# Scores of two key blocks joined by a copy and a predicated copy before one minimum, in place of a masked multiply and two folds

### Which function is being tuned?

```python
def reference(hidden, W_pack, W_o, conv_k, conv_v, router_w, w1, w2, w3):
    def attention(hidden):                       # 16 heads, 8 key/value heads, head size 128
        qkv = hidden @ W_pack
        q, k, v = split(qkv)
        q, k = rope(q), rope(k)
        k, v = causal_conv2(k, conv_k), causal_conv2(v, conv_v)
        scores = einsum("bqhd,bkhd->bhqk", q, k) / sqrt(128)
        mask = (j <= i) & (i - j < 128)
        probs = softmax(where(mask, scores, finfo.min))
        return einsum("bhqk,bkhd->bqhd", probs, v).reshape(b, s, 2048) @ W_o

    def mixture(x):                              # 8 experts, the best 4 of a token, normalised
        gates = top_4(softmax(x @ router_w))
        h1 = silu(einsum("th,ehi->eti", x, w1))
        h2 = silu(einsum("eti,eij->etj", h1, w2))
        return einsum("eth,te->th", einsum("etj,ejh->eth", h2, w3), gates)

    xn = layernorm(x)                            # x is 1 x 1024 x 256, fp32
    return x + attention(xn) + mixture(xn)
```

### What does the change do?

VectorE no longer multiplies the scores by a mask. For i > 0, ScalarE copies the scores of the block before (columns 0 to 127 of each head) from PSUM to `st`, and VectorE then overwrites `st`, where the own block is open, by a predicated copy of the own block's scores. One `tensor_reduce` takes the minimum of both heads. For i = 0 one addition of the mask writes both heads. The factor -SCALE moves out of the fold into the taps of the key convolution, multiplied once at the start. The next unit's scores wait for the join instead of the minimum. ScalarE's copy stands ahead of `high_unit(units[0])` in a step, or earlier in the last four units' steps. The loop over g is written out on every engine.

```diff
--- before.py
+++ after.py
@@ -37,6 +37,7 @@
 
 F32 = mybir.dt.float32
 F32R = mybir.dt.float32r
+U32 = mybir.dt.uint32
 ALU = mybir.AluOpType
 ACT = mybir.ActivationFunctionType
 AX_X = mybir.AxisListType.X
@@ -56,10 +57,9 @@
 GROUP = HEADS // KV_HEADS
 UNITS = KV_HEADS * TILES
 SCALE = 1.0 / float(np.sqrt(np.float32(HEAD_DIM)))
-MASKED = -1.0e30
+MASKED = 1.0e30
 X_LOADS = 4
 WARM_UP = 22
-HUGE = 3.0e38
 
 
 K_SLOT, Q0_SLOT, Q1_SLOT, V_SLOT = range(4)
@@ -131,7 +131,7 @@
         xn_lo = sb("xn_lo", [P, KC, TOKENS], F32R)
         cos_sb = sb("cos_sb", [P, TOKENS])
         sin_sb = sb("sin_sb", [P, TOKENS])
-        open_sb = sb("open_sb", [P, 2 * P])
+        own_side = sb("own_side", [P, P])
         first_mask = sb("first_mask", [P, P])
         key_sides = sb("key_sides", [P, 2, P])
         ident = sb("ident", [P, P])
@@ -170,7 +170,6 @@
         rot_sin = sb("rot_sin", [P, HALF])
         tap = sb("tap", [P, HALF])
         mixed = sb("mixed", [P, HALF])
-        fenced = sb("fenced", [P, GROUP, 2 * P])
         st = sb("st", [P, 4, GROUP * P])
         low = sb("low", [P, 4, 2])
         total = sb("total", [P, 4, 2])
@@ -245,7 +244,8 @@
         vt_mm = sem("vt_mm")
         vhi_done, vlo_done = sem("vhi_done"), sem("vlo_done")
 
-        s_mm, fenced_done, low_done, exp_done = sem("s_mm"), sem("fenced_done"), sem("low_done"), sem("exp_done")
+        s_mm, before_copied, joined = sem("s_mm"), sem("before_copied"), sem("joined")
+        low_done, exp_done, taps_scaled = sem("low_done"), sem("exp_done"), sem("taps_scaled")
         recip_done, norm_done = sem("recip_done"), sem("norm_done")
         pt_mm, unfolded, pthi_done, ptlo_done = sem("pt_mm"), sem("unfolded"), sem("pthi_done"), sem("ptlo_done")
         o_mm, ohi_done, olo_done = sem("o_mm"), sem("ohi_done"), sem("olo_done")
@@ -371,13 +371,7 @@
 
             for i in range(1, TILES):
                 step(-1, i)
-            for i in range(TILES):
-                step(0, i)
-
-            with eng.Fori(1, KV_HEADS - 2) as g:
-                for i in range(TILES):
-                    step(g, i)
-            for g in (KV_HEADS - 2, KV_HEADS - 1):
+            for g in range(KV_HEADS):
                 for i in range(TILES):
                     step(g, i)
             for i in range(4):
@@ -440,7 +434,7 @@
                 flat = taps.rearrange("(a g) c -> a (g c)", a=1)
                 sp.dma_start(conv[:, n * 2 * KV_HEADS:(n + 1) * 2 * KV_HEADS],
                              flat.to_broadcast([P, 2 * KV_HEADS])).then_inc(const_in, 16)
-            sp.dma_start(open_sb[:, :], window).then_inc(const_in, 16)
+            sp.dma_start(own_side[:, :], window).then_inc(const_in, 16)
             sp.dma_start(first_mask[:, :], mask).then_inc(const_in, 16)
             sp.dma_start(key_sides[:, :, :], sides).then_inc(const_in, 16)
             sp.dma_start(before[:, :], before_c).then_inc(const_in, 16)
@@ -463,8 +457,7 @@
                 sp.wait_ge(w3lo_done, 2 * e)
                 load_expert(w3_raw, w3_v, e, w3_in)
 
-            reload(1)
-            with sp.Fori(2, KV_HEADS) as e:
+            for e in range(1, KV_HEADS):
                 reload(e)
             sp.wait_ge(wolo_done, KV_HEADS - 1)
             load_wo(KV_HEADS - 1)
@@ -531,7 +524,7 @@
 
                 half = i * P // HALF
                 wait(pe, lo_done, rope_no(g, 6 if half else 2) + 1)
-                wait(pe, low_done, u)
+                wait(pe, joined, u)
                 for h in range(GROUP):
                     qs = slice(h * TOKENS + i * P, h * TOKENS + (i + 1) * P)
                     ks = slice(i * P, (i + 2) * P)
@@ -794,6 +787,15 @@
                 ts = slice(half * TILES // 2, (half + 1) * TILES // 2)
                 nc.scalar.copy(v_hi[:, ts, :].rearrange("p t d -> p (t d)"), pt_ps[:, :]).then_inc(vhi_done, 1)
 
+            def copy_before(g, i, u):
+
+                if i:
+                    wait(act, s_mm, u + 1)
+                    wait(act, pt_mm, u - 3)
+                    slot = st[:, i % 4, :].rearrange("p (h c) -> p h c", h=GROUP)
+                    both = s_ps[:, :].rearrange("p (h c) -> p h c", h=GROUP)
+                    nc.scalar.copy(slot, both[:, :, 0:P]).then_inc(before_copied, 1)
+
             def exponentials(i, u):
                 wait(act, low_done, u + 1)
                 for h in range(GROUP):
@@ -818,6 +820,8 @@
             def key_tap(g, p):
 
                 half = PARTS[p][1]
+                if is_number(g) and g == 0 and half == 0:
+                    act.wait_ge(taps_scaled, 1)
                 nc.scalar.activation(tap[:, :], k_raw[:, 1 + half * HALF:1 + (half + 1) * HALF], ACT.Copy,
                                      scale=conv[:, bass.ds(2 * g + 1, 1)]).then_inc(tap_done, 1)
 
@@ -847,6 +851,9 @@
                     take(pg, p)
                 for unit in deferred(g, i):
                     high_unit(unit)
+                g2, i2, u2 = unit_at(g, i, 2)
+                if unit_exists(u2) and drained(g, i):
+                    copy_before(g2, i2, u2)
                 for unit in to_split(g, i):
                     high_probs(*unit)
                 if keys:
@@ -861,6 +868,9 @@
                         nc.scalar.copy(logits_t[:, half, :], lt_ps[half][0:EXPERTS, :]).then_inc(lt_done, 1)
                 if units[0]:
                     tanh(units[0])
+                if unit_exists(u2) and not drained(g, i):
+                    copy_before(g2, i2, u2)
+                if units[0]:
                     high_unit(units[0])
                 if lead_in(g) and i == 4:
 
@@ -872,7 +882,6 @@
                     high_values(g, 1)
                 if units[1]:
                     tanh(units[1])
-                g2, i2, u2 = unit_at(g, i, 2)
                 if unit_exists(u2):
                     exponentials(i2, u2)
                 if units[1]:
@@ -968,6 +977,8 @@
                                         ALU.subtract).then_inc(shifted, 2)
 
             dve.wait_ge(const_in, 16 * 8)
+            nc.vector.tensor_scalar(conv[:, 0:2 * KV_HEADS], conv[:, 0:2 * KV_HEADS], -SCALE, None,
+                                    ALU.mult).then_inc(taps_scaled, 1)
 
 
             pairs = "p t (i j) -> p t i j"
@@ -1015,34 +1026,27 @@
                 wait(dve, y_done, tiles_before(g, i))
                 nc.vector.tensor_tensor(acc[:, j, :], acc[:, j, :], wo_ps[:, 0:HIDDEN], ALU.add).then_inc(acc_done, 1)
 
-            def fence(g, i, u):
+            def join(g, i, u):
 
 
                 wait(dve, s_mm, u + 1)
+                slot = st[:, i % 4, :].rearrange("p (h c) -> p h c", h=GROUP)
+                own = s_ps[:, :].rearrange("p (h c) -> p h c", h=GROUP)[:, :, P:2 * P]
                 if i:
-                    shape = [P, GROUP, 2 * P]
-                    both = s_ps[:, :].rearrange("p (h c) -> p h c", h=GROUP)
-                    nc.vector.tensor_tensor(fenced[:, :, :], both, open_sb[:, :].unsqueeze(1).to_broadcast(shape),
-                                            ALU.mult).then_inc(fenced_done, 1)
-
-            def fold_waits(g, i, u):
-
-
-                if i:
-                    wait(dve, fenced_done, (TILES - 1) * g + i)
-                wait(dve, pt_mm, u - 3)
-
-            def fold(i, u):
-
-
-                for h in range(GROUP):
-                    if i:
-                        a, b = fenced[:, h, 0:P], fenced[:, h, P:2 * P]
-                    else:
-                        a, b = s_ps[:, (2 * h + 1) * P:(2 * h + 2) * P], first_mask[:, :]
-                    last = nc.vector.tensor_tensor_reduce(st[:, i % 4, h * P:(h + 1) * P], a, b, -SCALE, HUGE,
-                                                          ALU.add, ALU.min, low[:, i % 4, h:h + 1])
-                last.then_inc(low_done, 1)
+                    wait(dve, before_copied, (TILES - 1) * g + i)
+                    side = own_side[:, :].bitcast(U32).unsqueeze(1).to_broadcast([P, GROUP, P])
+                    nc.vector.copy_predicated(slot, side, own).then_inc(joined, 1)
+                else:
+                    wait(dve, pt_mm, u - 3)
+                    nc.vector.tensor_tensor(slot, own, first_mask[:, :].unsqueeze(1).to_broadcast([P, GROUP, P]),
+                                            ALU.add).then_inc(joined, 1)
+
+            def lowest(i, u):
+
+
+                wait(dve, joined, u + 1)
+                slot = st[:, i % 4, :].rearrange("p (h c) -> p h c", h=GROUP)
+                nc.vector.tensor_reduce(low[:, i % 4, :], slot, AX_X, ALU.min).then_inc(low_done, 1)
 
             def by_cos(g, p):
                 slot, half = PARTS[p]
@@ -1079,6 +1083,8 @@
                 wait(dve, tap_done, kv_no(g, p) + 1)
                 if slot == K_SLOT:
                     src, at = k_raw, 2 * g
+                    if is_number(g) and g == 0 and half == 0:
+                        dve.wait_ge(taps_scaled, 1)
                     wait(dve, vt_mm, 2 * g + half)
                 else:
```

(7 more changed lines are left out.)

### What did one profiled run look like?

One profiled execution on the slowest core, in us unless ns is written; L12 is line 12 of the kernel. 1 busy time (PEld: TensorE's weight loads), 2 busy tenths in 40 slices (PEclk: granted clock), 3 DMA queues, 4 the chain that ended last, 5 costly groups with the idle time before them and its releaser, 6 DMA issues.

```text
span 706.1 us, 12384 instructions
## 1 busy us (share of the span) xinstructions
PE 641.3 (91%) x3704; PEld 552.8 (78%) x3704; DVE 568.7 (81%) x1089; ACT 401.4 (57%) x900; POOL 478.5 (68%) x396
## 2 busy tenths in 40 slices
PE   6899899998899988999889999899989999999976
PEld 6578787886788867788777977779778887888875
DVE  6677788888888778887888778888888888888775
ACT  3857556646557555564736656465555656655531
POOL 3676677676677668668586667667667686865643
PEclk9999999999999999999999999999999999999989
DMA  7320101001110011001110010100101000000001
GB/s 248 121 90 1 60 17 60 31 29 48 55 33 5 30 45 59 30 0 37 38 59 30 0 59 15 59 30 0 59 15 59 30 0 16 1 0 2 0 1 60
DMA packets 23165, 27.03 MB, mean 38 GB/s; under 512 B 1888, under 2 KB 16736, under 8 KB 23136
## 3 DMA queue, kind: packets, MB, share of 16 engines
q1 hardware_dynamic: 23136, 26.67, 11.2%
HBM read 25.62 MB, written 1.05 MB: 38 GB/s over the span
## 4 chain that ended last, share of the span: by engine, by line
DVE 48%; issue 20%; ACT 16%; PE 10%; DVEq 2%; POOL 1%; ACTq 1%; DMA 1%; SPq 0%; POOLq 0%
DVE st L1043 12%; DVE h_lo L1121 6%; ACT unit_sb L829 5%; DVE fenced L1025 5%; DVE pt L1103 5%; DVE unit_sb L1112 4%; ACT st L801 4%; DVE mixed L1086 3%; DVE rot L1074 3%; DVE acc L1130 2%; DVE ot_hi L1004 2%; DVE rot L1055 2%; PE h_ps L649 2%; DVEq L93 2%; ACT q_hi L788 1%
## 5 line engine op out<-in xcount | busy, mean ns | idle before, releaser
L801 ACT ACTIVATE st<-st,low 128x128 f32<-128x128 f32 x128 | 50.3, 395 | 172.3 <-DVE low L1043 172.3
L1112 DVE SCALAR_TENSOR_TENSOR unit_sb<-unit_sb,h_ps 128x512 f32<-128x512 f32 x128 | 87.5, 684 | 66.0 <-ACT unit_sb L829 66.0
L836 ACT CAST h_hi<-unit_sb 128x512 fp32r<-128x512 f32 x128 | 79.5, 621 | 71.7 <-DVE unit_sb L1112 70.2
L1267 POOL TENSOR_TENSOR h_lo<-unit_sb,h_hi 128x512 fp32r<-128x512 f32 x64 | 92.4, 1444 | 40.7 <-ACT h_hi L836 40.7
L622 PE MATMUL h_ps<-h_hi,w_hi 128*128 128x512 f32 x256 | 102.8, 401 | 12.9 <-DVE acc L1130 9.5
L1253 POOL TENSOR_TENSOR st<-st,recip 128x256 f32<-128x256 f32 x64 | 44.1, 690 | 92.0 <-DVE recip L1060 91.8
L1259 POOL TENSOR_TENSOR pt_lo<-pt,pt_hi 128x512 fp32r<-128x512 f32 (+1 forms) x62 | 77.5, 1249 | 42.4 <-ACT pt_hi L810 42.4
L623 PE MATMUL h_ps<-h_lo,w_hi 128*128 128x512 f32 x256 | 101.4, 396 | 0.0
L624 PE MATMUL h_ps<-h_hi,w_lo 128*128 128x512 f32 x256 | 101.2, 395 | 0.0
L1219 POOL TENSOR_TENSOR w_lo<-w_raw,w_hi 128x512 fp32r<-128x512 f32 x64 | 95.5, 1508 | 1.6 <-ACT w_hi L729 1.1
L1043 DVE CUSTOM_DVE_ANT_0 st<-fenced 128x128 f32<-128x128 f32 x112 | 93.1, 865 | 0.1
(11 more groups left out here) (156 smaller groups left out, 1930.0 us busy)
## 6 DMA issues: line engine op xcount, KB each, us to landing
w_raw<-in_L_ffn_w SPq DMA_DIRECT2D x16, 512.0 KB, 3.2
w_raw<-in_L_ffn_w SPq DMA_DIRECT2D x8, 1024.0 KB, 5.0
wa_raw<-in_L_attn_W_pack SPq DMA_DIRECT2D x16, 128.0 KB, 2.4
wa_raw<-in_L_attn_W_pack SPq DMA_DIRECT2D x8, 256.0 KB, 2.6
wo_raw<-in_L_attn_W_o SPq DMA_DIRECT2D x8, 256.0 KB, 2.5
acc<-in_L_attn_hidden SPq DMA_DIRECT2D x4, 256.0 KB, 3.8
out<-acc SPq DMA_DIRECT2D x8, 128.0 KB, 1.8
cos_sb<-in_cos SPq DMA_DIRECT2D x1, 512.0 KB, 5.8
```

The lines of the kernel that those rows point to most:

```text
L801: last = nc.scalar.activation(s, s, ACT.Exp, bias=low[:, i % 4, h:h + 1], scale=-1.0, accum_out=total[:, i % 4, h:h + 1])
L836: nc.scalar.copy(halves_of(layer)[0][:, c, :], unit_sb[:, c % 2, :]).then_inc(hhi_done, 1)
L1112: nc.vector.scalar_tensor_tensor(unit_sb[:, c % 2, :], unit_sb[:, c % 2, :], 1.0, h_ps[c % 2][:, :], ALU.add, ALU.mult).then_inc(silu_done, 1)
L1267: nc.gpsimd.tensor_tensor(lo[:, c, :], unit_sb[:, c % 2, :], hi[:, c, :].bitcast(F32), ALU.subtract).then_inc(hlo_done[0], 1)
```

### What were the times without the change?

| what | before |
|---|---|
| time, median of 3 runs | 708.38 us (707.34 to 709.43) |
| span of the profiled execution | 706.1 us |
| mean granted TensorE clock | 0.990 |
| TensorE busy | 641.3 us, 91% |
| VectorE busy | 568.7 us, 81% |
| ScalarE busy | 401.4 us, 57% |
| GpSimd busy | 478.5 us, 68% |
| DMA | 27.03 MB, mean 38 GB/s |

### Faster or slower?

Faster: a run takes 7.8% less time than it did.

The changed kernel takes 652.78 us (651.28 to 653.69) against 708.21 us (707.34 to 709.43): a ratio of 0.9216, with a 95% interval of 0.92 to 0.9232.

What follows compares the result with a forecast made beforehand. The prediction took TensorE to set the pace in the attention loop, with VectorE close behind. From the span of 706.1 us it took 32 us of TensorE's idle time, giving 674 us, with a range of 653 to 695 us.

Steps and rivals of the forecast that it cites:

- What VectorE loses: VectorE's work on the scores: one multiply and two folds go, two instructions come; 1.57 us a unit less, 88 us in all.
- half of TensorE's idle time: Attention loop: VectorE's lead takes away about half of TensorE's 64.8 us of idle time, 32 us off the end.
- The written-out loop taken as neutral: The loop written out in the program: taken for neutral, with no term in the sum.
- priced at 621 ns at most: ScalarE's added copy of 256 elements: at most 621 ns each, at most 35 us in all, which ScalarE has room for.
- the way to 740 us: 56 ScalarE copies land on the path, or longer code stalls engines: about 740 us; chance of slower by over 0.3%: 0.07.

### Why the prediction had the side right and the size wrong

**Main cause.** The kernel before folded two halves of a tile in SBUF, and such a fold takes 0.28 us alone but mostly 1.34 to 1.39 us beside a GpSimd instruction; 62 of its 112 folds met one. The folds stand in VectorE's order ahead of what TensorE waits for. With only the second operand taken from PSUM (which leaves out the mask of the own block) every fold took 0.27 to 0.29 us, and the kernel fell from 708.49 to 660.98 us. That is 47.5 us, where the whole change gives 55.4 us. The changed kernel has the same cure: the predicated copy reads its data from PSUM, the minimum has one input, and they keep to 430 to 460 and 403 to 420 ns with a GpSimd instruction beside them or without. Putting the new scores into the kernel with its loop left as it was gave 655.02 us, so this part of the change carries nearly all of it.

The Trainium skill states this in "SBUF — State Buffer", section "Who interferes with whom": a VectorE instruction with two SBUF inputs contends with a GpSimd instruction that reads SBUF, and whichever is second blocks until the first is done, while one with at most one SBUF input, outside the modes that use both ports for one tensor, does not. The traces agree: 0.28 to 0.29 us for the 50 folds without a GpSimd instruction beside them, 0.52 to 1.39 us for the 62 with one, and at most 0.289 us for all 112 once one operand lay in PSUM, 74 of them beside a GpSimd instruction.

**What VectorE loses.** The prediction took away one multiply of 680 ns and two folds of 865 ns, added two instructions at 418 ns each, and came to 1.57 us a unit (two heads and one query tile), 88 us in all. The new ones measured 447 and 407 ns, 1.56 us a unit, and VectorE's busy time fell by 84.1 us. This term was right. But 865 ns is a mean of two kinds of folds. The spread, 277 to 1385 ns with a median of 1337, would have shown delays that come in lumps, often two of over 1.3 us in a row, and once in each turn of the loop right before a matmul that waits.

**What a us of VectorE's work is worth.** It was not one price. Useless multiplies added to the changed kernel cost the end 14.5 us for 32.4 us more of VectorE's busy time and 29.9 us for 65.4 us, 0.45 and 0.46 us each. With the loop written out in both kernels, the new scores gave 38.4 us for 72.7 us (557.3 to 484.6), 0.53. In the loop, the folds' delay alone gave 47.5 us for 59.4 us (568.7 to 509.3), 0.80. So the high price belongs to the slow folds together with the loop; no run adds steady work in the loop, and that lumps cost more than steady work is not shown.

**The step that failed: half of TensorE's idle time, with its busy time taken as fixed.** The prediction said that TensorE had 64.8 us of idle time (706.1 - 641.3), and that half of it, 32 us, would go. Two things were off. The half was too small: the idle time fell by 38.5 us, to 26.3. And the busy time of 641.3 us was left out of the sum, but it fell by 17.7 us with the same matmuls, which is the larger miss; 38.5 + 17.7 = 56.2 us is the whole difference of the spans. The sum also set out from the profiled span of 706.1 us and not from the time of 708.4 us, which made it 2.3 us too low; without that the forecast would have been 676 us. Busy time holds part of each stall: matmuls of 512 columns in a row start 0.23 us apart and are shown 0.39 us long, and the first after a stall is shown 0.47 to 0.50 us long at full clock. It also holds the half-clock stretches. Counted from start to start over the whole trace, all time beyond 0.2335 us after a 512-column matmul, 0.1185 us after a 256-column one and 0.12 us after a smaller one or a transpose adds up to 98.0 us before and 43.2 us after. So the room was 98.0 us and not 64.8 us, and 54.8 us of it went.

The Trainium skill has a rule on this in "Perfetto Trace Analysis", section "Identifying the Most-Contended Engine": TensorE's matmul busy share is not a good measure of how close a kernel is to its limit, and the share of the weight loads is one of the two to use in its place. In this trace the loads' busy time hardly moved (552.8 to 549.0 us) while their share rose from 78% to 84%.

**The granted clock.** The prediction did not count it. Before, TensorE's clock was at 1.2 GHz for 3.4 us twice in the loop, the first of them 1.2 us after the 1.90 us wait for the gated sum had ended, the second right at the end of such a wait, and again for about 7 us near the end; three other waits of the same kind and length were followed by none. After, there is only a stretch of 3.4 us near the end, and the one in which the last instructions lie. The mean granted clock rose from 0.990 to 0.997. If half of each stretch is lost, my estimate from these rows is 3 to 5 us, and it is part of the 54.8 us above and no gain beside them. It is rather an upper bound: two runs of the changed kernel at 0.991 and 0.997 took 652.98 and 652.58 us. The other kernels had such stretches at other places, so not each of them hangs on a change in the waits.

**The written-out loop taken as neutral.** On the new scores it was: 655.02 us in the loop against 652.78 us, with overlapping intervals. On the old ones it was not: written out alone it gave 691.14 us, 17.4 us less than before. TensorE's wait for the gated sum, VectorE's addition of an expert's output, was gone; it had cost 1.9 us once in each turn of the loop. In the loop VectorE paused 0.19 us behind the masked multiply, and 0.03 us without it; in the loop the next instruction, a multiply of the rotary embedding with both operands in SBUF, fell behind one of GpSimd's and took 1.78 us, written out it came ahead of it and took 0.69 us. That this pause is the cause was not tried apart. The two parts of the change overlap, since both take away the same waits, and can't be added: 17.4 us for the loop alone, 53.6 us for the scores alone, 55.4 us together.

**ScalarE's copy.** It was priced at 621 ns at most and feared to land on the path. It took 364 ns, and VectorE waited for it 4.7 us in all, so the way to 740 us that the prediction named did not come. The next unit's scores may start in the changed kernel once the two blocks are joined; with them held back until the minimum it took 654.78 us, so this earlier start is worth nothing that can be told.

### What carries over to other kernels?

Look at least, median and most of an instruction, not at its mean alone: two levels point to a second cause, and the way out is to find it and take it away, here by leaving one operand in PSUM, which one edit of a line did for 47.5 us. Do not take TensorE's idle time for the whole of what it waits: count from the start of one matmul to the start of the next. Two changes that remove the same wait do not add, so try each without the other before one is credited.

### What did the runs show of the hardware that was not expected?

- A fold of 128 x 128 elements with both operands in SBUF took 0.28 us alone and mostly 1.34 to 1.39 us beside GpSimd. The same instruction with one operand in PSUM took 271 to 289 ns in all 112 cases, 74 of them beside GpSimd.
- With 91.8 us of useless multiplies of PSUM data on VectorE, the durations of all its instructions added up to 80.2 us more: those with two operands in SBUF became shorter, a multiply of the rotary embedding from 1368 to 1213 ns on the mean.
- In the hardware loop VectorE paused for 0.19 us between two instructions where the written-out program paused for 0.03 us, and the second of them took 1.78 us in place of 0.69 us, as it then began behind one of GpSimd's instructions.
- The predicated copy with the mask in SBUF and the data in PSUM took 430 to 460 ns for 256 elements; 53 of the 56 had GpSimd beside them.
